# Experts' results added in memory, routing inside the feature loop, and no barrier ahead of the experts

**Profiler page.** How to read it: one execution, slowest core, us unless ns; L and a number is a source line. 1 busy time by engine, 2 the same in 40 slices (tenths; PEclk the granted TensorE clock), 3 DMA queues, 4 the chain that set the end, 5 groups by cost and what they waited for, 6 DMA issues and landing times.

```text
span 3555.0 us, 45452 instructions; the slowest of 8 cores (3505.4 to 3555.0 us)
## 1 busy us (share of the span) xinstructions
PE 2906.3 (82%) x16236; PEld 1514.8 (43%) x16236; DVE 1031.4 (29%) x1487; ACT 1256.0 (35%) x1909; POOL 461.6 (13%) x484
## 2 busy tenths in 40 slices
PE   5479888774899999999999999431889989979984
PEld 4423322232566666666666666100321222234442
DVE  3234322240000000000000000377464545433553
ACT  2135266501222222222222222011456777605541
POOL 0210000014222222222222221111000000000000
PEclk7589865587999999999999999555886787789997
DMA  9820100058384886579298510553210000080004
GB/s 299 154 51 1 29 1 1 24 185 139 71 162 83 175 144 150 105 166 179 57 177 158 98 37 13 201 183 132 36 25 1 1 1 1 1 244 24 1 13 153
DMA packets 120380, 326.70 MB, mean 92 GB/s; under 512 B 46476, under 2 KB 47740, under 8 KB 103142
## 3 DMA queue, kind: packets, MB, share of 16 engines
q0 software_dynamic: 71024, 179.41, 28.3%
q1 hardware_dynamic: 49142, 144.38, 12.1%
HBM read 893.75 MB, written 86.51 MB: 276 GB/s over the span
## 4 chain that ended last, share of the span: by engine, by line
PE 68%; DMA 10%; DVE 8%; ACT 4%; issue 4%; DVEq 2%; POOL 2%; ACTq 1%; SPq 1%; another core or an unknown queue 0%; POOLq 0%
PE psC L918 11%; PE psA L903 8%; PE psB L903 8%; PE psD L918 5%; DMA xrw<-x_sorted 4%; PE psB L1114 2%; DMA x_mid<-xw 2%; PE psA L772 2%; PE psB L772 2%; PE psD L1042 2%; PE psD L838 2%; ACT pbuf L1292 1%; PE psC L747 1%; PE psA L1027 1%; PE psA L1029 1%
## 5 line engine op out<-in xcount | busy, mean ns | idle before, releaser
L918 PE MATMUL psC<-xT,w1t 128*128 128x256 bf16 x3928 | 516.5, 275 | 61.3 <-DMA w1t<-moe_w,cstf 49.7
L1239 ACT ACTIVATE h1r<-psC,bias 128x256 bf16<-128x256 f32 x491 | 232.4, 473 | 707.7 <-PE psC L918 680.6
L903 PE MATMUL psA<-w2t,h1r 128*128 128x512 bf16 x1472 | 441.9, 382 | 41.9 <-DVE yst L1587 41.9
L918 PEld LDWEIGHTS psC<-xT,w1t 128*128 128x128 bf16 x3928 | 386.2, 99 | 209.1 <-issue 66.7
L903 PE MATMUL psB<-w2t,h1r 128*128 128x512 bf16 x1472 | 440.8, 381 | 0.0
L1573 DVE COPY xT<-psD 128x1024 bf16<-128x1024 bf16 x46 | 31.8, 692 | 940.8 <-PE psD L891 939.5
L657 POOL DMA_INDIRECT w2t<-moe_w,cstf x184 | 181.8, 988 | 943.6 <-PE psB L903 918.1
L918 PE MATMUL psD<-xT,w1t 128*128 128x256 bf16 x1960 | 258.1, 275 | 2.5 <-DMA w1t<-moe_w,cstf 2.5
L1239 ACT ACTIVATE h1r<-psD,bias 128x256 bf16<-128x256 f32 x245 | 115.9, 473 | 347.3 <-PE psD L918 339.7
L918 PEld LDWEIGHTS psD<-xT,w1t 128*128 128x128 bf16 x1960 | 192.9, 99 | 75.7 <-issue 4.1
L903 PEld LDWEIGHTS psB<-w2t,h1r 128*128 128x128 bf16 x1472 | 144.8, 98 | 176.6 <-issue 5.1
(11 more groups left out here) (477 smaller groups left out, 4347.3 us busy)
## 6 DMA issues: line engine op xcount, KB each, us to landing
y_sorted<-yst SPq DMA_DIRECT2D x46, 512.0 KB
x_sorted<-zrow SPq DMA_DIRECT2D x46, 256.0 KB, 4.6
xrw<-x_sorted SPq DMA_DIRECT2D x46, 256.0 KB, 12.1
xtf<-x SPq DMA_DIRECT2D x4, 2048.0 KB, 22.7
xn_rows<-scrf SPq DMA_DIRECT2D x16, 512.0 KB, 9.3
fx<-x SPq DMA_DIRECT2D x16, 512.0 KB, 5.2
x_mid<-fx SPq DMA_DIRECT2D x16, 512.0 KB, 3.7
xtf<-x_mid SPq DMA_DIRECT2D x16, 512.0 KB
```

What stands on the lines that cost most here:

```text
L903: ins = e.matmul(half(t, hh), h1r[(32 * b + fc) % 8].ap()[:, 128 * t:128 * t + 128], w2s(fc, hh), start=(fc == 0), stop=(fc == 31))
L918: ins = e.matmul(up_ps(n), w1s(fc, kc), xTs(b, kc), start=(kc == 0), stop=(kc == 7))
L1239: e.activation(out=h1r[n % 8].ap(), in_=up_ps(n), func=AF.Gelu, bias=bias3.ap()[:, n:n + 1], scale=1.0).then_inc(sem("gelu"), 1)
```

**Timings so far.**

| what | value |
|---|---|
| time, median of 3 runs | 3550.92 us (3549.84 to 3833.29) |
| time of the profiled execution | 3556.58 us |
| its span, slowest core (core 5) | 3555.0 us |
| span of the other cores | 3505.4 to 3536.7 us |
| busy TensorE / VectorE / ScalarE / GpSimd | 2906.3 / 1031.4 / 1256.0 / 461.6 us |
| bytes moved by DMA on that core | 326.70 MB |

**Reference program.**

```python
xn = _layernorm(x)
x = x + linear_attention(xn) + moe(xn)          # layer 0
xn = _layernorm(x)
x = x + latent_attention(xn) + coupling_net(xn) # layer 1

def moe(x):                                     # E = 8, TOP_K = 2, F = 4096
    logits = x @ Wr.T + br
    topk_vals, topk_idx = top_k(logits, 2); topk_w = softmax(topk_vals)
    for e in range(E):
        cw = sum(topk_w * (topk_idx == e), axis=-1)
        y = gelu(x @ W1[e].T + b1[e]) @ W2[e].T + b2[e]
        out = out + cw[:, None] * y
    z = out + x
    return (z - mean(z)) * rsqrt(var(z) + 1e-12) * ln_w + ln_b
```

**Patch.** Six things change together.

- Routing moves from ahead of layer 0's projections into its feature loop: VectorE computes it when the features begin. What is scattered is no longer rows but 8 bytes per slot (token number and weight); the rows are gathered by token number, block by block, from the normalized rows.
- The barriers around the routing and ahead of the experts go. The first expert's weights are split into 8 tiles each and placed where layer 0's tiles come free, during the feature loop and the output projection.
- Each block's rows are multiplied by the token's weight, the weighted bias is added, and an indirect DMA adds them in memory to z, which starts as a copy of the normalized rows.
- The first three down products of a block are issued together, two up products later.
- The combining stage, the norm of layer 1, its transposes and the latent projections become one pipeline over groups of four tiles, with one barrier ahead of it; the bias ln_b goes into the output projection's bias.
- The first norm works on quarters of x as they arrive.

```diff
 # SyncE
-        for k in range(2 * NBK):
-            e.dma_start(out=xs_d[128 * k:128 * k + 128, :], in_=zrow.ap()).then_inc(sem("zf"), 16)
+        for k in range(2):
+            e.dma_start(out=xn_d[T + 128 * k:T + 128 * k + 128, :], in_=zrow.ap()).then_inc(sem("xn_st"), 16)
...
-        e.wait_ge(sem("xn_st"), 16 * NT)
-        barrier(e, 1)
+        e.wait_ge(sem("xn_st"), 16 * (NT + 2))
+        e.dma_start(out=z_d, in_=xn_d).then_inc(sem("z_0"), 16)
...
+        e.wait_ge(sem("tk_s"), 16 * 2 * NT)
+        e.dma_start(out=tks3, in_=tk_d.rearrange("(s p) c -> p s c", p=128)).then_inc(sem("tk_l"), 16)
...
-        barrier(e, 2)
-        for b in range(NBK):
-            for t in range(2):
-                if b >= 2:
-                    e.wait_ge(sem("x_tp"), 2 * (b - 2) + t + 1)
-                e.dma_start(out=xrw[2 * (b % 2) + t].ap(), in_=xs_d[256 * b + 128 * t:256 * b + 128 * t + 128, :]).then_inc(
-                    sem("xrw%d" % (2 * (b % 2) + t)), 16)
...
-        for i in range(NT):
-            e.dma_start(out=XTt(i), in_=xm_d[128 * i:128 * i + 128, :]).then_inc(sem("xm_ld"), 16)
...
+        barrier(e, 1)
+
+        e.dma_start(out=lnw4.ap(), in_=di["moe_lnw"]).then_inc(sem("c4"), 16)
+        for i in range(NT + 8):
+            if i >= 8:
+                e.wait_ge(sem("xres"), i - 7)
+                e.dma_start(out=xm_d[128 * (i - 8):128 * (i - 8) + 128, :], in_=xm4[i % 8].ap()).then_inc(
+                    sem("xr_st%d" % (i % 8)), 16)
+            if i < NT:
+                if i >= 8:
+                    e.wait_ge(sem("zs"), i - 7)
+                e.dma_start(out=z4[i % 8].ap(), in_=z_d[128 * i:128 * i + 128, :]).then_inc(sem("zx%d" % (i % 8)), 16)
...
+                e.dma_start(out=xm4[i % 8].ap(), in_=xm_d[128 * i:128 * i + 128, :]).then_inc(sem("zx%d" % (i % 8)), 16)
 # GpSimd
-        for i in range(NT):
-            for k in range(2):
-                e.indirect_dma_start(out=xs_d, out_offset=bass.IndirectOffsetOnAxis(slots[:, 16 * k + i:16 * k + i + 1], 0),
-                                     in_=acc_t(i), in_offset=None).then_inc(sem("xsort"), 16)
-        e.wait_ge(sem("xsort"), 16 * 2 * NT)
-        barrier(e, 1)
...
-        barrier(e, 2)
+        e.wait_ge(sem("route"), 1)
+        for j in range(2 * NT):
+            e.indirect_dma_start(out=tk_d, out_offset=bass.IndirectOffsetOnAxis(slots[:, j:j + 1], 0),
+                                 in_=sct.ap()[:, 2 * j:2 * j + 2], in_offset=None).then_inc(sem("tk_s"), 16)
...
+        def rows_in(b):
+            for t in range(2):
+                k = 2 * (b % 2) + t
+
+                if b >= 2:
+                    e.wait_ge(sem("x_tp"), 2 * (b - 2) + t + 1)
+                e.indirect_dma_start(out=xrw[k].ap(), out_offset=None, in_=xn_d,
+                                     in_offset=bass.IndirectOffsetOnAxis(tki[:, 2 * b + t:2 * b + t + 1], 0)).then_inc(
+                    sem("xrw%d" % k), 16)
...
+        def rows_out(b):
+
+            for t in range(2):
+                k = 2 * (b % 2) + t
+                e.wait_ge(sem("y_cp"), 2 * b + t + 1)
+                if b >= 1 and t == 0:
+                    for t_ in range(2):
+                        e.wait_ge(sem("yst%d" % (2 * ((b - 1) % 2) + t_)), 16 * ((b - 1) // 2 + 1))
+                e.indirect_dma_start(out=z_d, out_offset=bass.IndirectOffsetOnAxis(tki[:, 2 * b + t:2 * b + t + 1], 0),
+                                     in_=yst[k].ap(), in_offset=None, compute_op=OP.add).then_inc(sem("yst%d" % k), 16)
+
+
+        w1_in(0, 0)
+        w1_in(0, 1)
+        for g in (5, 4, 3, 2):
+            e.wait_ge(sem("f_ft"), 16 * (11 - 2 * g) + 8)
+            w2_in(0, g)
+
+        e.wait_ge(sem("f_kv"), 8)
+        w1_in(0, 2)
+        w2_in(0, 1)
+        w1_in(0, 3)
+        w1_in(0, 4)
+
+        e.wait_ge(sem("tki"), 1)
+        e.wait_ge(sem("xn_st"), 16 * (NT + 2))
+        e.wait_ge(sem("f_nd"), 32)
+        rows_in(0)
+        e.wait_ge(sem("f_hd"), 32)
+        w2_in(0, 0)
+        w1_in(0, 5)
+        w1_in(0, 6)
+        rows_in(1)
+        e.wait_ge(sem("f_bl"), 1)
+        w1_in(0, 7)
+
+        e.wait_ge(sem("f_om"), NT)
+        bias_in(0)
+        w2_in(0, 6)
+        w2_in(0, 7)
+        bias_in(1)
+        e.wait_ge(sem("z_0"), 16)
+        for b in range(1, NBK):
+            if b + 1 < NBK:
+                rows_in(b + 1)
+                bias_in(b + 1)
             for g in range(8):
...
+                e.wait_ge(sem("up_mm"), 32 * (b - 1) + 4 * g + 4)
+                w1_in(b, g)
+                e.wait_ge(sem("down_mm"), 32 * (b - 1) + 4 * g + 4)
+                w2_in(b, g)
+            rows_out(b - 1)
...
 # TensorE
+                if p == 0 and g == 3:
+
+                    e.wait_ge(sem("mask"), 1)
+                    e.matmul(half(3, 0)[:, 0:128], mbf.ap()[:, 128:256], mbf.ap()[:, 0:128], start=True, stop=True)
+                    e.matmul(half(3, 1)[:, 0:128], mbf.ap()[:, 256:384], mbf.ap()[:, 0:128], start=True,
+                             stop=True).then_inc(sem("cnt"), 1)
...
-                if n >= LAG:
+                if b > 0 and fc in (3, 4):
+                    pass
+                elif b > 0 and fc == 5:
+                    for c in range(3):
+                        down(b, c)
+                elif n >= LAG:
                     down((n - LAG) // 32, (n - LAG) % 32)
...
 # VectorE, end of a block
-                e.tensor_copy(yst[k].ap(), PAIRS[t].ap()).then_inc(sem("y_cp"), 1)
...
+                e.scalar_tensor_tensor(out=yst[k].ap(), in0=PAIRS[t].ap(), scalar=tks3[:, 2 * b + t, 1:2], in1=b2w[t].ap(),
+                                       op0=OP.mult, op1=OP.add).then_inc(sem("y_cp"), 1)
...
 # VectorE, the pipeline behind the experts
+        e.wait_ge(sem("c4"), 16)
+        spread_z(0)
         for tt in range(4):
...
+            for i in range(4):
+                z = z4[(4 * tt + i) % 8].ap()
+                e.scalar_tensor_tensor(out=z, in0=z, scalar=s4[:, 48 + 2 * i:49 + 2 * i], in1=lnw4.ap(), op0=OP.subtract,
+                                       op1=OP.mult)
+            e.wait_ge(sem("ln_sq"), 2 * tt + 1)
+            e.reciprocal(s4[:, 60:64], s4[:, 56:60])
+            e.drain()
+            for i in range(4):
+                n = 4 * tt + i
+                xm = xm4[n % 8].ap()
+                ins = e.scalar_tensor_tensor(out=xm, in0=z4[n % 8].ap(), scalar=s4[:, 60 + i:61 + i], in1=xm, op0=OP.mult,
+                                             op1=OP.add)
+                ins.then_inc(sem("zs"), 1)
+            e.drain().then_inc(sem("xres"), 4)
+            spread(tt, 80, lambda i: xm4[(4 * tt + i) % 8].ap())
```

More of the change, by code:

```diff
@@ L280, in build_nc @@
     stgt = [tile_at("stg%d" % b, 1024, F32, S1 + 4096 * b) for b in range(2)]
-    xrow = [tile_at("xrow%d" % b, 1024, BF16, S1 + 8192 + 2048 * b) for b in range(4)]
+    zrow = tile_at("zrow", 1024, F32, S1 + 12288)
     stats = tile_at("stats", 16 * 12, F32, S1 + 16384)
@@ L323, in build_nc @@
     LAG = 3
[L326 to L333, removed]
+    xm4 = [tile_at("xm4_%d" % b, 1024, F32, _B + 4096 * b) for b in range(8)]
+    z4 = [tile_at("z4_%d" % b, 1024, F32, S3 + 16384 + 4096 * b) for b in range(8)]
+    lnw4 = tile_at("lnw4", 1024, F32, S3 + 65536)
+    l1r = [tile_at("l1r%d" % b, 1024, BF16, S3 + 69632 + 2048 * b) for b in range(4)]
+    sm4 = [tile_at("sm4_%d" % b, 160, F32, S3 + 77824 + 640 * b) for b in range(4)]
     fwq = tile_at("fwq", 8192, BF16, _B)
@@ L339, in build_nc @@
     fv = tile_at("fv", 24576, BF16, _B)
-    fx = [tile_at("fx%d" % b, 1024, F32, _B + 4096 * b) for b in range(4)]
-    fbo = tile_at("fbo", 1024, F32, _B + 16384)
+    fx = [tile_at("fx%d" % b, 1024, F32, _B + 106496 + 81920 + 4096 * b) for b in range(4)]
+    fbo = tile_at("fbo", 1024, F32, _B + 106496 + 98304)
+    flb = tile_at("flb", 1024, F32, _B + 40960)
     F0 = _B + 106496
@@ L451, in g_v, with bank_no, pbank, bank_before @@
         return 89 + 2 * m
+    def bank_no(g):
+        return g % 6 if g < 24 else g % 8
+    def pbank(g):
+        return half(bank_no(g) // 2, bank_no(g) % 2)
+    def bank_before(g):
+        return max([q_ for q_ in range(g) if bank_no(q_) == bank_no(g)], default=-1)
     def by_act(g):
-        return g < 16 or (24 <= g < 88 and g % 4 >= 2) or (g >= 88 and g % 2 == 0)
+        return (g < 24 and g % 6 < 4) or (24 <= g < 88 and g % 4 >= 2) or (g >= 88 and g % 2 == 0)
     N_ACT = [sum(1 for q_ in range(g_ + 1) if by_act(q_)) for g_ in range(152)]
@@ L563, in sp_program @@
[L563 to L570, removed]
@@ L592, in sp_program @@
+        for k in range(8):
+            e.wait_ge(sem("xr_st%d" % k), 32)
+        e.drain().then_inc(sem("xm_done"), 1)
         e.wait_ge(sem("av_mm"), NS)
@@ L672, in pool_program @@
+        rows_out(NBK - 1)
+        for k in range(4):
+            e.wait_ge(sem("yst%d" % k), 16 * ((NBK + 1 - k // 2) // 2))
+        barrier(e, 1)
+        e.wait_ge(sem("zx7"), 32)
```

(129 more changed lines are left out.)

421 lines of the change are left out of this document (184 added, 237 removed).

**Outcome.** Faster: a run takes 4.2% less time than it did.

The changed kernel takes 3391.49 and 3406.59 us where the kernel before took 3545.8 to 3550.92: a ratio of 0.9578, 95% interval 0.9525 to 0.9631. That is faster by about 150 us, where the prediction had 315. Left out, here and in the experiments, are slow executions in which one die ran at a lower granted clock (3455.65, 3466.86 and 3555.65 us of the changed kernel, 3440.2 of experiment 1, 3410.3 of experiment 4).

The account below looks back on a forecast made before the run. The prediction took TensorE to bound the experts and waits to bound the routing, first weights and tail around them. Gains of 50, 10, 65, 25 and 158 us summed to 308, from 3551 to about 3243; it took 3235 us, range 3160 to 3340.

Parts of the forecast that it names:

- cost a little: Expert stage: the added gathers and additions in memory take only a little from the gain, which stays at 25 us.
- the step about TensorE's wait for the result copies: Experts: delaying a block's first down product by two up products hides most of TensorE's 41.9 us wait for yst copies.
- The forecast's own counter-case: Experts, strongest way to no gain: in-order additions on the weights' queue hold each of 23 blocks some 13 us; about 3535 us.
- Routing: Ahead of the feature stage: the 70.0 us stretch leaves the path, 20 us is given back; gain 50 us.
- 80 us off the start: Start to first projection matmul: the 70.0 us routing stretch leaves, and the first norm begins on a quarter of x, 10.
- VectorE's chain of small operations ahead of a mask: Feature loop: the chain starts with the features; TensorE reaches its mask wait after about three quarters of the first head pair.
- I give back 20 us: Feature loop: 20 us of the routing gain is lost again to TensorE's wait for its mask.
- First weights: Ahead of the experts: loading most weights and rows during features removes nearly all of 72 us idle; gain 65 us.
- Tail: After the experts: stretches of 238.0, 45.7 and 44.3 us become one pipeline, 170 of 328 us; gain 158 us.

Follow-up runs that it names:

- experiment 1: The changed kernel with each block's result rows stored plainly at their tokens' rows instead of added in memory: 3339.15 us.
- experiment 4: The changed kernel without the 32 scatters of token numbers and weights (8 bytes per slot), slots keeping dummy rows with weight 0: 3354.42 us.

**Why the prediction was wrong, and where it was right.**

**Main cause of the missing gain: the weights of a new expert come too late, because the additions in memory hold up the one queue that both use.** The forecast had the experts gain 25 us, with the words that gathers and additions in memory "cost a little". That term failed. The expert stage grew by 81.4 us, from 1306.1 to 1387.5 between its first and last result copy. With the transfers of the result rows (and the waits for them) left out it took 1282.2 us, almost exactly the forecast's 1281; with the rows stored in the same place without adding 1326.3; with everything done, but additions, row and bias gathers moved behind three pairs of the new weights, 1319.5. The half of the step about TensorE's wait for the result copies was right: 41.9 us became 6.0, and an ordinary block went from 58.5 us to 56.9 at best.

What the forecast assumed is that transfers off TensorE's path are nearly free. In an ordinary block they are (57.8 us in the middle); where the expert changes, 16.8 MB of weights need the 16 DMA engines for 87 to 102 us out of two blocks, 114 us at 56.9 us each. Additions, row and bias gathers ahead of them moved their start from 5 to about 16.5 us after the block's end, and the slack was gone. TensorE then waited 83.3 us for weights over the stage and ran at the lower clock behind the waits: in one such block 14.6 us of waits and 7.2 us of slower matmuls make up the whole excess, 78.7 instead of 56.9 us.

**The forecast's own counter-case had the right mechanism at the wrong place.** It held each of the 23 blocks up by 13 us, by additions in order on the queue that also issues weights, and came to 3535 us. The additions do stand in order ahead of the weights, but only blocks with a new expert's weights on the way feel it: seven on each core, on the slowest by 12 to 22 us each (68.6 to 78.7 against 56.9), 125.7 us in sum.

**Routing: right in what leaves the path, short in what comes back.** The forecast took 80 us off the start and gave 20 back in the feature loop. The start lost 75.3 us; the feature loop gave back 73.6. The forecast's reason, VectorE's chain of small operations ahead of a mask, was of the right size: cores 4 to 7 reach the second pair of heads at 412 to 414 us, some 10 us of it given back. What the term "I give back 20 us" left out stands on cores 0 to 3: ScalarE stands still there for up to 22.2 us at a time, 68.2 in sum on core 3, with TensorE's sums ready, while GpSimd issues 55 small indirect transfers, 32 scatters of the routing's 8 bytes per slot and 23 gathers of the first bias. Without the 32 scatters about 40 us of the delay went, from 469 to 476 us to 430.8 to 431.8; without the 23 gathers too, on another chip, all eight cores reached that point at 407 to 416 us. That the scatters bring their part about is shown, for the gathers it is argued; how they stop ScalarE, and why on one die alone, is open.

**First weights: 49.9 us of 65.** The forecast took nearly all the idle time ahead of the experts away by loading weights during the features. That idle time went (TensorE is busy for 61.39 of the 65.00 us ahead of the first result), but the output projection before it, with the DMA engines busy for 0.96 of its stretch, grew from 57 to 91 us. VectorE's largest wait in it (720 to 811 us, core 3: total us, times, longest) is for the loads of x that it adds to the projection; in the kernel before, on core 5, the projection has no wait for a transfer:

```profile
DVE fx L1674 <- DMA fx<-x: 43.8, 12, 10.8
```

That the weights' transfers slow these loads was read from the trace and not tried alone.

**Tail: right in the total.** From the last result copy to the values of layer 1 it is 171.2 us shorter, against 158 forecast. The forecast added up 110 us of VectorE's work, 40 until the first rows and 20 to drain. VectorE started 24.6 us after its last result copy, and was busy for 90.4 us of the 135 behind, so it did not bind that stretch all the time: the total fits better than the terms do, and a part of that is luck. The rest of layer 1 is 23.0 us shorter in the table, which is chance: it is another core, with a higher granted clock, and over all eight cores that stretch took 945.8 us before and 943.6 after.

**The sum.** 53.6 us (feature loop) + 106.4 (experts) + 15.1 (first weights) + 4 (start and pairs) - 13.2 (tail) - 23.0 (rest, by chance) = 142.9 us, of a forecast sum of 308: that leaves the 165.1 by which the spans differ. With the transfers of the result rows and the 55 small ones left out the kernel took 3258.03 us, 23 above the 3235 that was forecast (the kernel before took 3593.96 beside it): these two causes make up most of the miss.

**What to carry to other kernels.**

A queue that feeds a double buffer has a budget only where the large load comes: work it out there (time of the load against the time in which its tiles come free and are wanted), and count each transfer that is issued ahead of it, with the time of its own packets, even if it is free in every other block. Issue the large load first and let the rest follow: that alone, with the same work done, took 68 us off the expert stage of one core here, 29 to 86 over the eight. Small transfers issued in a row deserve a look at the engines that have nothing to do with them: compare the dies before trusting one core. When TensorE waits a few us many times, add the slower matmuls behind the waits to their price.

**What the runs showed of the hardware.**

- An addition in memory is dear per packet: where a block's 256 packets of 4096 bytes on the software queue were additions alone they averaged 382 ns, and 159 to 160 where they were plain stores on the same queue; over the stage, bias gathers included, 339 against 185.
- The new weights, 2048 packets of 8192 bytes, held 16 DMA engines for 84 to 102 us in every kernel. The Trainium skill (DMA: Bandwidth & Descriptors, section "Two DMAs through the same engine are not ordered") says that descriptors of one queue start in order. The traces agree: with the additions issued ahead the weights' stream began 14.4 to 17.0 us after the result copy, with additions and gathers issued behind the first weights 3.5 to 4.8 us.
- Short waits inside a full stream of TensorE cost more than their length: behind one of 2.29 us eight matmuls took up to 1.92 us instead of 1.04, behind one of 5.06 us 1.87, at a granted clock of 0.50 to 0.59 instead of 1.00.
- Small indirect transfers issued back to back (about 1.23 us each) went with gaps of up to 22.2 us on ScalarE, on cores 0 to 3 only. The same cores also left fewer semaphore records in that trace (14900 to 15849 against 18038 to 18057 on cores 4 to 7), so that "remote" there may name a releaser that was not recorded. Fewer records alone do not make such gaps: with the small transfers left out it was cores 4 to 7, on another chip, that had fewer (15481 to 15814 against 17150 to 17171), and no core had a gap.
